# Splitting self-attention weights inside the last cross-attention out-product, and moving a context copy behind the first exponentials

**Profiler page.** One profiled execution on the slowest core, in us unless ns is written; L12 is line 12 of the kernel. 1 busy time (PEld: TensorE's weight loads), 2 busy tenths in 40 slices (PEclk: granted clock), 3 DMA queues, 4 the chain that ended last, 5 costly groups with the idle time before them and its releaser, 6 DMA issues. The chain is left out here.

```text
span 1289.0 us, 25547 instructions
## 1 busy us (share of the span) xinstructions
PE 1229.4 (95%) x8066; PEld 984.6 (76%) x8066; DVE 993.4 (77%) x2649; ACT 817.8 (63%) x1691; POOL 781.8 (61%) x607
## 2 busy tenths in 40 slices
PE   6999987899999999999999999879999997899998
PEld 5777766799999999999999998667888785444444
DVE  6556656877777777787787777499999997888885
ACT  5533236877787787787777776335555555566665
POOL 5223457988888888888888886045555454344342
PEclk9999988999999999999999999989999999999999
DMA  7526785444444444444444444341111110000000
GB/s 269 206 90 213 261 256 157 149 142 140 142 149 140 143 144 147 140 141 150 140 143 148 140 146 162 139 143 50 50 49 49 57 42 1 9 25 24 24 16 34
DMA packets 110472, 153.77 MB, mean 119 GB/s; under 512 B 8912, under 2 KB 83024, under 8 KB 107344
## 3 DMA queue, kind: packets, MB, share of 16 engines
q1 hardware_dynamic: 110416, 153.05, 37.3%
HBM read 119.46 MB, written 33.55 MB: 119 GB/s over the span
## 5 line engine op out<-in xcount | busy, mean ns | idle before, releaser
L1242 PE MATMUL ps<-wvo,yt 128*128 128x512 f32 x768 | 214.8, 405 | 2.0 <-DVE yt L996 2.0
L923 POOL TENSOR_TENSOR stage<-stage,rinv 128x1024 f32<-128x1024 f32 x64 | 121.3, 1896 | 96.0 <-ACT stage L1098 88.8
L1090 ACT ACTIVATE stage<-stage,nb 128x257 f32<-128x257 f32 x256 | 127.6, 501 | 72.8 <-DVE nb L1010 72.8
L1242 PEld LDWEIGHTS ps<-wvo,yt 128*128 128x128 f32 x768 | 131.5, 188 | 21.2 <-DVE yt L996 2.7
L1690 PE MATMUL s_ps<-self_wqkv,s_xnt 128*128 128x512 f32 x576 | 144.0, 404 | 3.1 <-ACT s_xnt L1604 1.8
L912 POOL TENSOR_TENSOR queries_or_context<-cx,queries_or_context 128x1028 fp32r<-128x1028 f32 x63 | 138.6, 2200 | 3.5 <-ACT queries_or_context L1085 3.5
L1690 PEld LDWEIGHTS s_ps<-self_wqkv,s_xnt 128*128 128x128 f32 x576 | 107.4, 191 | 30.2 <-ACT self_wqkv L1661 1.8
L1199 PE MATMUL ps<-kvt,latents_or_queries 128*128 128x256 f32 x768 | 125.0, 286 | 2.2 <-POOL latents_or_queries L212 2.2
L1199 PEld LDWEIGHTS ps<-kvt,latents_or_queries 128*128 128x128 f32 x768 | 110.3, 192 | 7.8 <-POOL latents_or_queries L212 2.7
L1838 POOL TENSOR_TENSOR f_hq<-f_h,negmagic 128x2048 bf16<-128x2048 f32 x15 | 54.0, 3601 | 96.8 <-ACT f_h L1939 96.8
L1010 DVE CUSTOM_DVE_ANT_0 stage<-ps,stage 128x256 f32<-128x256 f32 x256 | 109.4, 481 | 0.9 <-issue 0.9
(11 more groups left out here) (230 smaller groups left out, 3155.6 us busy)
## 6 DMA issues: line engine op xcount, KB each, us to landing
cx<-in_ctxT SPq DMA_DIRECT2D x64, 514.0 KB, 4.3
qn_d<-stage SPq DMA_DIRECT2D x8, 2048.0 KB, 6.7
stage<-qn_d SPq DMA_DIRECT2D x126, 128.0 KB, 2.1
stage<-qr_d SPq DMA_DIRECT2D x126, 128.0 KB, 2.8
stage<-in_Wffn SPq DMA_DIRECT2D x64, 192.0 KB, 2.9
stage<-in_Wffn SPq DMA_DIRECT2D x16, 768.0 KB, 4.7
qr_d<-ln_buf SPq DMA_DIRECT2D x32, 256.0 KB, 4.4
ln_buf<-in_x SPq DMA_DIRECT2D x16, 256.0 KB, 6.5
```

The costliest lines, as they stand in the source:

```text
L923: pool.tensor_tensor(pr[:, u, :, 0:LM], pr[:, u, :, 0:LM], rinv[:, u, :].rearrange("p (a b) -> p a b", b=1).to_broadcast([P, 4, LM]), ALU. ...
L1090: last = act.activation(pr[:, u, g, :], pr[:, u, g, :], ACT.Exp, bias=nb[:, u, g:g + 1], scale=-1.0, accum_out=rsum[:, u, g:g + 1])
L1242: last = pe.matmul(CB, yt[:, ty, b, k, :], wvo[:, a, head(k), :], start=(k + i == 0), stop=(k == H - 1 and i == 2))
```

**Timings so far.**

| what | value |
|---|---|
| runs | 1287.45, 1290.92, 1291.42 us |
| profiled execution, its own time | 1290.79 us |
| its span and granted TensorE clock | 1289.0 us, 0.985 |
| PE busy | 1229.4 us (95%) |
| VectorE (DVE) busy | 993.4 us (77%) |
| ScalarE (ACT) busy | 817.8 us (63%) |
| GpSimd (POOL) busy | 781.8 us (61%) |

**Computes.**

```
x = x + xattn(layernorm(x), ctx, ids)   # 64 batches of 32 tokens and 257 context rows, 16 heads
x = x + attn(layernorm(x))              # causal self-attention, 16 heads of 32
x = x + ffn(layernorm(x))               # ternary weights, activations rounded to 8 bits

# xattn
kv_c = kv @ W_kvc;  q_c = q @ W_dq
scores = (q_nope . k_nope + q_rope . k_rope) * scale, a window of 9 keys
out = softmax(scores) @ v;  return out @ W_o
# attn
q, k, v = x @ Wq.T, x @ Wk.T, x @ Wv.T  # q and k rotated
return softmax(q k / sqrt(32), causal) @ v @ Wo.T
# ffn: weights w -> clip(round(w / mean|w|), -1, 1) * mean|w|
```

**Modification.** One arena now holds the context parts, the out-product's input (yt), the queries and, in the self stage, all four split self weights; buffers of the query stage share it too. The high parts of weights 0, 1 and 3 (Wq, Wk, Wo) are copied by ScalarE after its last key-stage work, and their low parts are subtracted by VectorE before the last residual, in arena parts that are no longer read. Weight 2 (Wv) is split in the self stage. Tile 1 is normalised and turned earlier, the first feed-forward loads no longer wait for the splits, and comparisons and low tokens of tiles 0 and 1 change places. In the key stage the copy of context 2 goes from the end of slot 0 to behind the exponentials in slot 1, and some waits for the query stores are placed elsewhere.

```diff
+def self_weights_high(act, e, i):
+    act.copy(e.weights[i][:, 0].rearrange("p c n -> p (c n)"), e.raw(i)).then_inc(e.wh_s, 1)
+def self_weights_low(dve, e, i, high):
+    dve.wait_ge(e.wh_s, high)
+    dve.tensor_tensor(e.weights[i][:, 1].rearrange("p c n -> p (c n)"), e.raw(i),
+                      e.weights[i][:, 0].rearrange("p c n -> p (c n)").bitcast(F32), ALU.subtract).then_inc(e.wl_s, 1)
...
 # key stage, sync, load(0)
                         if j == 3 and not (isinstance(p, int) and t < 1):
+                            if isinstance(p, int) and p == 0:
+                                for u in range(2):
+                                    sp.wait_ge(qn_out[u], 16 * (TILES // 4))
+                                    sp.wait_ge(qr_out[u], 64 * (TILES // 4))
                             load_residual(t - 1, (s // 4 + 1) % 2)
...
 # key stage, vector
+                        if isinstance(p, int) and n == 0:
+                            for i in range(2):
+                                dve.wait_ge(qr_out[i], 64 * (TILES // 4))
+                            dve.memset(krot_lo[0:R, :].bitcast(F32), 0.0)
                         rotary_keys_low(n)
...
                 self_norm(dve, e, e.xn0[:], e.xn0[:], 0)
+                self_weights_low(dve, e, 0, 1)
+                self_weights_low(dve, e, 1, 2)
+                self_weights_low(dve, e, 3, 3)
                 residual(TILES - 1, 1, 8 * TILES)
...
 # key stage, scalar
                         if one:
                             exps(n - 1, 1 - u)
-                        if isinstance(p, int) and n == 3:
-                            for i in range(2):
-                                act.wait_ge(qr_out[i], 64 * (TILES // 4))
+                        if isinstance(p, int) and n == 1:
+                            context_high(2, 32, 0)
...
-                        if not (lastp and s >= 6):
+                        if not (lastp and s >= 6) and not (isinstance(p, int) and n == 0):
                             context_high(n + 2, 64 * p + 16 * ((s + 2) // 2) + 16, s % 2)
...
                 out_high(B - 1, TILES - 1, 1, 3)
+                act.wait_ge(e.w_in[0], 32)
+                act.wait_ge(kv_done, B)
+                self_weights_high(act, e, 0)
+                act.wait_ge(e.w_in[1], 16)
+                act.wait_ge(c_done, TILES - 1)
+                self_weights_high(act, e, 1)
+                act.wait_ge(e.w_in[3], 16)
+                act.wait_ge(s_done, 2 * B)
+                self_weights_high(act, e, 3)
...
 # self-attention, sync
-                sp.dma_start(x_all[:, 0:2, :], x_mid[:, 0:2, :]).then_inc(x_in, 16)
+                sp.dma_start(x_all[:, 0:4, :], x_mid[:, 0:4, :]).then_inc(x_in, 16)
                 sp.dma_start(ts[:], tab_s).then_inc(x_in, 16)
-                sp.wait_ge(xm_out, 16 * TILES)
-                sp.dma_start(x_all[:, 2:TILES, :], x_mid[:, 2:TILES, :]).then_inc(x_rest_in, 16)
...
-                sp.wait_ge(wl_s, 3)
                 load(0)
+                sp.wait_ge(xm_out, 16 * TILES)
+                sp.dma_start(x_all[:, 4:TILES, :], x_mid[:, 4:TILES, :]).then_inc(x_rest_in, 16)
...
 # self-attention, vector, pair
+                        second = isinstance(p, int) and n == 1
-                        if more:
+                        if more and not start:
                             norm_stats(n + 1)
...
-                        if not start:
+                        if not (start or second):
                             after(dve, wt_s, n)
                             negatives(n, u, 16 * p + 16)
-                        if more:
+                        if more and not start:
                             norm(n + 1, 1 - u)
...
                         if start:
-                            weights_low(3, wo)
                             negatives(n, u, 16)
+                        if second:
+                            after(dve, wt_s, n)
+                            negatives(n, u, 16)
+                        if start or second:
+                            low_tokens(n + 1)
                         ternary(n, u)
...
                 low_tokens(0)
-                for i in range(3):
-                    weights_low(i, wqkv[:, :, i])
...
                 dve.wait_ge(mean_s, 2)
+                self_weights_low(dve, e, 2, 4)
+                norm_stats(1)
+                norm(1, 1)
                 pair(0)
...
 # self-attention, scalar
-                for i in range(4):
-                    act.wait_ge(w_in[i], 16 if i else 32)
...
+                tokens(0)
+                act.wait_ge(w_in[2], 16)
+                self_weights_high(act, e, 2)
                 pair(0)
...
 # self-attention, tensor, pair
                         project(V, 2, first=start).then_inc(v_done, 1)
+                        if start:
+                            tokens_turn(n + 1, 1 - u)
```

More of the change, by code:

```diff
@@ L46, in after @@
         eng.wait_ge(sem, count)
-Early = namedtuple("Early", "stage xn0 power stats mv veps rstd carrier raw w_in xm_out set_s bn_s ve_s rstd_s xn_s")
+Early = namedtuple("Early", "stage arena weights xn0 power stats mv veps rstd carrier raw w_in wh_s wl_s xm_out set_s bn_s ve_s rstd_s xn_s")
 Front = namedtuple("Front", "identb magic negmagic power xn xr xq xqt xm xm2 xinv x127 gu stats mv veps rstd carrier "
@@ L60, in make_early @@
     stage = sb("stage", [P, 8200])
-    return Early(stage, sb("s_xn0", [P, D]), sb("s_power", [P, 1]), sb("s_stats", [P, 6]),
+    arena = sb("context_outs_or_self_weights", [P, 4 * DC * (LK + 1) + 6 * D * 4], F32R)
+    outs = 4 * DC * (LK + 1)
+    weights = [arena[:, i:i + 2 * DC * D].rearrange("p (a c n) -> p a c n", a=2, c=DC)
+               for i in (0, outs, outs + 2 * DC * D, outs + 4 * DC * D)]
+    return Early(stage, arena, weights, sb("s_xn0", [P, D]), sb("s_power", [P, 1]), sb("s_stats", [P, 6]),
                  sb("s_mv", [P, 2]), sb("s_veps", [P, 1]), sb("s_rstd", [P, 1]), sb("s_carrier", [P, 1]),
                  lambda i: stage[:, 2048 * (2, 1, 0, 3)[i]:2048 * (2, 1, 0, 3)[i] + 2048],
-                 [sem(f"self_weights_loaded{i}") for i in range(4)], sem("x_mid_stored"),
+                 [sem(f"self_weights_loaded{i}") for i in range(4)], sem("self_weights_high"), sem("self_weights_low"), sem("x_mid_stored"),
                  sem("self_constants_set"), *(sem("s_" + k) for k in ("mean_var", "var_eps", "rstd", "xn_ready")))
+def self_weights_high(act, e, i):
[4 more added lines that the diff above has]
+                      e.weights[i][:, 0].rearrange("p c n -> p (c n)").bitcast(F32), ALU.subtract).then_inc(e.wl_s, 1)
 def self_rsqrt(pool, e, n):
@@ L233, in cross_attention @@
     cx = sb("cx", [P, 2, DC * LK])
-    area = sb("queries_or_context", [P, 4 * DC * (LK + 1)], F32R)
+    area = e.arena[:, 0:4 * DC * (LK + 1)]
     cxs = area.rearrange("p (u a c n) -> p u a c n", u=2, a=2, c=DC)
-    ql_or_qn = sb("latents_or_queries", [P, 4096], F32R)
+    ql_or_qn = e.arena[:, 4 * DC * (LK + 1) + 8192:]
     qs = Queries(ql_or_qn, ql_or_qn[:, 0:2048].rearrange("p (u a n) -> p u a n", u=2, a=2),
@@ L268, in query_stage @@
     ql = qs.shared.rearrange("p (c k n) -> p c k n", c=CH, k=2)
-    wn0 = sb("wn0", [P, 2, H, KVC], F32R)
-    wn1 = sb("wn1", [P, H, KVC], F32R)
-    wqr0 = sb("wqr0", [P, 2, H * R], F32R)
+    outs = e.arena[:, 4 * DC * (LK + 1):4 * DC * (LK + 1) + 8192]
+    wn0 = outs[:, 0:4096].rearrange("p (a h k) -> p a h k", a=2, h=H)
+    wn1 = outs[:, 4096:6144].rearrange("p (h k) -> p h k", h=H)
+    wqr0 = outs[:, 6144:8192].rearrange("p (a n) -> p a n", a=2)
     wqr1 = sb("wqr1", [P, H * R], F32R)
-    ln_buf = sb("ln_buf", [P, 4096])
     wuv_st = sb("wuv_st", [P, H, KVC])
@@ L281, in query_stage @@
     carrier = sb("carrier", [P, 1])
+    ln_buf = sb("ln_buf", [P, 4096])
     st_flat = e.stage[:, 0:8192]
@@ L804, in key_stage @@
     krot = sb("krot", [P, LM], F32R)
-    krot_lo = sb("krot_lo", [P, LM], F32R)
     qn_l = e.stage[:, 2048:3072].rearrange("p (u n) -> p u n", u=2)
@@ L813, in key_stage @@
     pr = e.stage[:, 6144:8200].rearrange("p (u g n) -> p u g n", u=2, g=4)
+    carrier = sb("x_carrier", [P, 4])
+    pt = sb("pt", [P, 2, KT, D], F32R)
+    xres = sb("xres", [P, 2, D])
     nb = sb("nb", [P, 2, 4])
@@ L816, in key_stage @@
     rinv = sb("rinv", [P, 2, 4])
-    pt = sb("pt", [P, 2, KT, D], F32R)
-    carrier = sb("x_carrier", [P, 4])
+    krot_lo = sb("krot_lo", [P, LM], F32R)
     wpart = sb("wpart", [P, 3, B])
-    xres = sb("xres", [P, 2, D])
-    yt = sb("yt", [P, 2, 2, H, P], F32R)
+    yt = e.arena[:, 4 * DC * (LK + 1):4 * DC * (LK + 1) + 8192].rearrange("p (t a h q) -> p t a h q", t=2, a=2, h=H)
     wc_in = [sem("ffn_chunk_loaded0"), sem("ffn_chunk_loaded1")]
@@ L885, in _ @@
                 load(0)
-                for u in range(2):
-                    sp.wait_ge(qn_out[u], 16 * (TILES // 4))
-                    sp.wait_ge(qr_out[u], 64 * (TILES // 4))
                 load(1)
@@ L1057, in _ @@
```

(44 more changed lines are left out.)

**Estimate beforehand.** Cross-attention was taken as paced by TensorE, self-attention by VectorE, so savings at either start should last. 3 us (keys) plus 4.5 us (self stage) gave 7.5 us off 1290.9, so 1283.4 us, range 1279 to 1289.

**Effect.** Run time went down by 0.73%.

The changed kernel takes 1280.86 us (median of 5 runs, 1278.93 to 1281.63); on the same chip the kernel before takes 1289.62 us (1287.45 to 1291.42). The ratio is 0.9927 with a 95% interval of 0.9916 to 0.9938: 8.8 us less. The forecast was 1283.4 us, range 1279 to 1289; it was counted from the 1290.92 us of three runs, and the median of five runs of the same kernel lies 1.3 us lower.

The account below looks back on a forecast made before the run.

Parts of the forecast that it names:

- VectorE paces this stage: Self-attention: VectorE is busy 217 of 235 us, so time saved where the stage starts should stay saved to the end.
- the second projection: Start of self-attention: TensorE's second projection, at 850.98 us before, should start near 845, about 6 us sooner.
- The three subtractions fit: End of cross-attention: three weight subtractions (6.7 us) fit VectorE's 8.58 us wait, about 818.6 to 825.5, without delaying the residual.
- What goes back: Self-attention: 1.3 of the 6 us is lost as tile 1's negative-threshold comparisons move behind its rotary work; 4.5 us kept.
- The early turn of tile 1: Start of self-attention: tile 1's normalisation and tokens come early, counted within the about 6 us gain.
- The key start: Start of the keys: exponentials run in ScalarE's idle time, ending near 198.7 us; 3 us off TensorE's 4.65 us wait.
- The feared way to the other side: Out-weights or tokens and table load late, holding VectorE, and next slot's waits eat the key saving: about 1293 us; slower 0.05.

**Why the prediction was right, and where its sum was off.**

**The main cause of the 8.8 us is that three weight subtractions of VectorE (each makes the low part of a weight), 6.69 us in all, moved out of the self-attention stage into VectorE's idle time during the last out-product.** The trace shows the self stage, from its first turn to the turn that opens the feed-forward, shrink from 251.1 to 244.8 us. With the splits put back in the self stage and everything else of the change kept, it was 251.9 us long and the kernel took 1289.28 us, 8.4 us more than the changed kernel and 1.3 us below the 1290.59 us of the kernel before beside it. With the splits kept and the order of tiles 0 and 1 put back it was 244.2 us and the kernel took 1280.53. The prediction said that VectorE paces this stage, and it does: the subtractions were worth 6.7 to 7.1 us there (250.9 less 244.2 in the old order of tiles, 251.9 less 244.8 in the new one). The second cause is the start of the key stage, where the exponentials now go ahead of a context copy: with that copy put back alone the kernel took 1284.37 us, 3.5 us more.

**How a subtraction at the start reaches TensorE.** Of the four subtractions before, three stood ahead of tile 0's rotary products and one right behind them; after the change one is left, ahead of them. Tile 0 runs through VectorE's rotary products, GpSimd's additions, the turns, the scores, and only then comes the second projection. VectorE's rotary products begin 12.4 us after the stage's first turn before (841.05 less 828.67) and 7.6 us after it in the changed kernel (831.69 less 824.09). GpSimd adds to this. The stage's first turn, the first rotary product and the two additions, from the timeline of the kernel before:

```profile
828.67 0.63 PE L1699 MATMUL s_ps<-ident,s_xn 128*128 128x128 f32 x4 [1.54 <-PEq L855]
...
841.05 0.69 DVE L1485 TENSOR_TENSOR stage<-s_ps,ts 128x512 f32<-128x512 f32 x1
...
842.47 4.54 POOL L1419 TENSOR_TENSOR stage<-stage 128x512 f32<-128x512 f32 x2 [1.92 <-DVE stage L1487]
```

and the product and the additions of the changed kernel, whose first turn starts at 824.09:

```profile
831.69 0.69 DVE L1516 TENSOR_TENSOR stage<-s_ps,ts 128x512 f32<-128x512 f32 x1
...
833.12 2.70 POOL L1450 TENSOR_TENSOR stage<-stage 128x512 f32<-128x512 f32 x2 [1.92 <-DVE stage L1518]
```

Before, the fourth weight's subtraction (two inputs in SBUF, 2.32 us at 843.57) runs beside them. In the five traces with that subtraction there they take 4.53 or 4.54 us, in the three without it 2.70. The Trainium skill, GPSIMD Engine Reference, section Specifications, says that GpSimd shares its SBUF interfaces with VectorE, with contention when a VectorE instruction has two SBUF inputs. The traces agree with that rule, 4.54 against 2.70 us. The prediction had no term for GpSimd. Together the second projection starts 15.0 us after the first turn instead of 22.3, where the prediction had about 6 us.

**The three subtractions fit: right.** They were forecast for the idle 8.6 us ahead of the last residual, if the last weight's load came in time. They ran from 813.65 to 820.34 us and left 2.25 us idle. The out-product beside them took 11.46 us where it took 11.19, but not because of them: with the new buffers alone, and no subtraction beside it, it took 11.46 us too.

**What goes back: right in kind, too large.** The prediction took 1.3 us off, because tile 1's comparisons move into a stretch that VectorE bounds. With that order undone the stage is 0.6 us shorter (244.2 against 244.8), and the new order alone made it 1.0 us longer (251.9 with the splits put back, 250.9 with neither). So the self stage gave 6.3 us where 4.5 were kept (6 less 1.3 is 4.7): this is a term that was mis-sized, by its two inputs, 6 for 7.3 and 1.3 for 0.6 to 1.0. The early turn of tile 1, which the prediction counted among the reasons, moved the second projection by at most 0.2 us: with it and the comparisons put back, that projection started 15.2 us after the first turn and not 15.0.

**The key start: right wait, one mechanism left out.** The exponentials ahead of the context copy were to take 3 us off a TensorE wait of 4.65 us. The wait fell to 1.76 us, 2.9 less. But the third slot came 4.8 us nearer to the first, 17.97 us instead of 22.80: 2.6 us up to the second slot's rotary scores (10.0 us after the first's instead of 12.6), and 2.2 us behind them, where TensorE's waits stayed as they were (7.96 us instead of 10.18 to the third's). What the prediction left out is TensorE's clock. Before, the granted clock over the slot behind the wait is 0.58 of full speed; the window line of the kernel before gives its length, the busy us of TensorE, its weight loads, VectorE, ScalarE and GpSimd, the clock, the DMA share and the GB/s:

```profile
204.60:211.00 6.40, 5.72 (x26) 5.53 (x26) 2.94 (x14) 4.43 (x12) 5.64 (x5) 0.58 0.34 113
```

and after the shorter wait it is 1.00:

```profile
200.90:205.00 4.10, 3.45 (x27) 3.25 (x28) 2.96 (x15) 3.44 (x9) 3.44 (x4) 1.00 0.59 149
```

Mostly the lower of the two levels, 1.2 GHz, in the one, and 2.4 GHz in the other. The kernel before with 32 useless transposes in that wait, and nothing else changed, took 1287.36 us against 1289.64: the clock alone is worth about 2 us. From the second slot's to the third's rotary scores that run has 7.97 us, as the changed kernel has; its granted clock there is 1.00. The Trainium skill, TensorE: Matmul & The Clock Gate, Part 1, says that "the default state is throttled, and activity releases the throttle"; the run with the transposes agrees, with 0.28 us for a matmul that takes 0.42 behind the idle wait. By whole runs the size of the key start is less sharp than by traces: 3.5 us less time with it than without it in the changed kernel, 4.5 us in the kernel before (1286.14 against 1290.59 us with the copy moved alone).

**Missed: the price of the new buffers.** The prediction gave them none. With only the buffers, the places of some waits and the first token load changed the kernel took 1291.6 us against 1289.64 (ratio 1.0014, 1.0004 to 1.0023). The stretch between the first and the last residual of the key stage is 540.9 to 542.6 us in the five traces with the new buffers and 539.4 to 539.7 in the three without (the 542.6 has 1.5 us of a lower clock in it). The moved subtractions run at its end, but without them it is as long, 540.9 us with the buffers alone. The loss is small and steady, about 0.09 us for most tiles, which take 38.4 us each. TensorE is busy for over 99% of the stretch at a granted clock of 1.00 in both, so there is no wait to be named; the cause stays open, and the runs don't separate buffers from waits.

**The sum.** Predicted: 3 for the keys, 4.5 for the self stage, 7.5 in all. Seen in the traces: 4.83 and 6.30, less 1.47 for the buffers, 9.7; measured by medians, 8.8. The two undersized gains and the missing cost went against each other, so the total came out closer than its terms, and that closeness is luck. A further 1.3 us of the distance between the forecast 1283.4 and the measured 1280.86 us is the base, 1290.92 us where five runs gave 1289.62. The feared way to the other side, a late load that holds VectorE ahead of the last residual, didn't come about.

**What to carry to other kernels.**

Where an engine paces a stage from its first microsecond, preparation that it does there can be worth about its full length (here 6.7 to 7.1 us for 6.69) if it can run in that engine's idle time at the end of the stage before; what has to be arranged is dead memory to write to, and that can have a price of its own, to be measured alone. When a wait of TensorE gets shorter, look also at how fast the matmuls behind it issue. Undo each part of a change of several parts singly: here the early splits carried most, the new order of two tiles cost 0.6 to 1.0 us of its stage, and the new buffers with their waits cost 1.8 us.

**What the runs showed that was not expected.**

- 32 transposes, 3.66 us in all, whose results nobody reads, took 2.3 us off the kernel (ratio 0.9981, 0.9972 to 0.9990): the granted clock behind the filled wait was 1.00, and 0.58 behind the idle one of 4.65 us. A wait of 1.76 us left the clock at 1.00; one of 2.42 us was followed by matmuls at 0.28 and then at 0.41 us.
- Two GpSimd additions of 128x512 take 4.54 us beside a VectorE subtraction of 128x2048 with two SBUF inputs and 2.70 us beside comparisons with one.
- Moving buffers, with some waits, slowed a stretch of 540 us by 1.2 us or more in which TensorE is busy over 99% of the time. The last out-product, 48 matmuls, took 11.46 us where it took 11.19, both at a granted clock of 1.00.
- The query stage, the same work in all eight kernels, ended within a band of 3.7 us (first key matmul at 182.4 to 186.1 us with the new buffers, at 183.1 to 184.5 with the old), so a difference of that size between the spans of two single profiles says little about the change.
